# Weights split before the norm's products, the first maxima sent before the values, the last unit's sums inverted in place, one wait per max matmul

**Profiler page.** One profiled execution on the slowest core, in us unless ns is written; L12 is line 12 of the kernel. 1 busy time (PEld: TensorE's weight loads), 2 busy tenths in 40 slices (PEclk: granted clock), 3 DMA queues, 4 the chain that ended last, 5 costly groups with the idle time before them and its releaser, 6 DMA issues.

```text
span 3409.1 us, 53379 instructions
## 1 busy us (share of the span) xinstructions
PE 3282.6 (96%) x17904; PEld 1767.8 (52%) x17904; DVE 2610.2 (77%) x5570; ACT 1779.8 (52%) x2231; POOL 2266.3 (66%) x1679
## 2 busy tenths in 40 slices
PE   5998999999999999999999999999999999999996
PEld 4674555544555555545555555554455555555542
DVE  6887887777778778776878768786778778777783
ACT  4774445554554555554554555554554555555543
POOL 3224776676767766676767767676766767676773
PEclk7999999999999999999999999999999999999998
DMA  2223222211222212221222222221122212322120
GB/s 91 83 65 109 52 54 75 80 52 42 55 81 74 50 44 80 77 56 44 56 78 73 50 50 65 87 58 48 47 80 69 56 47 68 86 63 56 40 66 19
DMA packets 334674, 215.30 MB, mean 63 GB/s; under 512 B 178808, under 2 KB 279288, under 8 KB 333368
## 3 DMA queue, kind: packets, MB, share of 16 engines
q1 hardware_dynamic: 324896, 177.27, 20.4%
q10 hardware_dynamic: 9504, 34.61, 2.5%
HBM read 173.68 MB, written 37.03 MB: 62 GB/s over the span
## 4 chain that ended last, share of the span: by engine, by line
PE 86%; DVE 5%; ACT 4%; POOL 3%; issue 2%; DMA 1%; SPq 0%; ACTq 0%; POOLq 0%; DVEq 0%
PE sc L584 27%; PE pv L598 26%; PE mxp L568 10%; PE sc L545 8%; PE sc L616 3%; PE sc L606 2%; PE sc L623 2%; PE sc L630 2%; POOL acc L1215 1%; DVE q_lo L1067 1%; ACT q_hi L835 1%; PE sc L556 1%; PE sc L648 1%; PE sc L653 1%; DVE k_lo L1064 1%
## 5 line engine op out<-in xcount | busy, mean ns | idle before, releaser
L1215 POOL TENSOR_TENSOR acc<-acc,probs 128x512 f32<-128x512 f32 x1024 | 1426.2, 1399 | 491.5 <-ACT probs L884 392.0
L1077 DVE CUSTOM_DVE_ANT_0 junk<-mxp,c_all 128x512 f32<-128x512 f32 x2048 | 1326.4, 687 | 380.9 <-PE mxp L568 377.9
L884 ACT ACTIVATE probs<-sc 128x1024 f32<-128x1024 f32 x1024 | 1051.5, 1028 | 435.7 <-PE sc L584 371.7
L598 PE MATMUL pv<-probs,v_slot 128*64 128x512 f32 x4096 | 935.4, 598 | 0.0
L1096 DVE TENSOR_TENSOR acc<-acc,probs 128x512 f32<-128x512 f32 x512 | 779.6, 1523 | 64.2 <-POOL acc L1208 22.4
L1208 POOL TENSOR_TENSOR acc<-probs 128x512 f32<-128x512 f32 x256 | 324.7, 1290 | 348.0 <-ACT probs L884 348.0
L598 PEld LDWEIGHTS pv<-probs,v_slot 128*64 128x64 f32 x4096 | 271.3, 136 | 501.6 <-issue 499.1
L568 PE MATMUL mxp<-k_hi,q_hi 64*128 64x512 f32 x2048 | 481.9, 464 | 0.0
L584 PE MATMUL sc<-q_hi,k_hi 64*128 64x512 f32 x2048 | 444.4, 425 | 28.3 <-DVE k_lo L1064 13.9
L584 PE MATMUL sc<-q_row,k_row 64*128 64x512 f32 x2048 | 411.9, 391 | 9.1 <-DMA q_row<-m_hi 9.1
L584 PE MATMUL sc<-q_hi,k_lo 64*128 64x512 f32 x2048 | 411.4, 392 | 0.0
(11 more groups left out here) (197 smaller groups left out, 3403.5 us busy)
## 6 DMA issues: line engine op xcount, KB each, us to landing
c_all<-c_scratch SPq DMA_DIRECT2D x128, 512.0 KB, 4.0
v_scratch<-st_val ACTq DMA_DIRECT2D x64, 512.0 KB, 2.6
v_slot<-v_scratch SPq DMA_DIRECT2D x128, 256.0 KB, 3.6
rb<-reciprocal_scratch SPq DMA_DIRECT2D x128, 256.0 KB, 4.1
q_row<-m_hi SPq DMA_DIRECT2D x1024, 0.5 KB, 2.0
w_raw<-in_W_qkv SPq DMA_DIRECT2D x64, 128.0 KB, 2.8
hid<-route_scratch SPq DMA_DIRECT2D x8, 1024.0 KB, 7.0
w_raw<-in_W_r SPq DMA_DIRECT2D x64, 64.0 KB, 2.7
```

The source lines that it names most:

```text
L598: last = nc.tensor.matmul(pv[64 * h:64 * h + 64, :], v_slot[:, s, kt, 64 * h:64 * h + 64], probs[:, i, h, :], start=(kt == 0), stop=(kt == 7))
L884: nc.scalar.activation(probs[:, step % 4, :, :], sc[:, r:r + 2, :], ACT.Exp, scale=SCALE).then_inc(exp_done, 1)
L1077: nc.vector.tensor_tensor_reduce(junk[:, (at + h) % 3, :], mxp[:, (at + h) % 3, :], c_all[:, h, c * HALF:(c + 1) * HALF], -1.0, 3.0e38, AL ...
L1215: nc.gpsimd.tensor_tensor(acc[:, n % 2, half, h, :], acc[:, n % 2, half, h, :], probs[:, i, h, :], ALU.add).then_inc(add_done[half][h], 1)
```

**Old kernel.**

| what | value |
|---|---|
| median of 3 runs | 3407.29 us (3404.62 to 3409.88) |
| the profiled execution: its time, its span | 3410.85 us, 3409.1 us |
| TensorE (PE) busy | 3282.6 us, 96% of the span |
| VectorE (DVE) busy | 2610.2 us, 77% |
| GpSimd (POOL) busy | 2266.3 us, 66% |
| ScalarE (ACT) busy | 1779.8 us, 52% |
| chain that ended last | PE 86%, DVE 5%, ACT 4%, POOL 3% |

**Computes.**

```python
qkv = h @ W_qkv[i]
q, k, val = jnp.split(qkv, 3, axis=-1)          # 16 heads of 64
kr = (r @ W_r[i]).reshape(s_len, H, DH)
AC = jnp.einsum('bqhd,bkhd->bhqk', q + u, k)
BD = jnp.einsum('bqhd,khd->bhqk', q + v, kr)
prob = jax.nn.softmax((AC + BD) * inv_sqrt_d, axis=-1)
vec = jnp.einsum('bhqk,bkhd->bqhd', prob, val).reshape(b, s_len, H * DH)
h = layer_norm(h + vec @ W_o[i], ln1_g[i], ln1_b[i])
ff = jax.nn.relu(h @ W_ff1[i] + b_ff1[i]) @ W_ff2[i] + b_ff2[i]
h = layer_norm(ff, ln2_g[i], ln2_b[i])
...
x = x + s * g          # s: the four layers of the normalised x, g: the experts' gate
```

**Modification.** Four separate edits. (1) GpSimd splits the next unit's weights at the start of a unit's round 0, ahead of the norm's products of that round instead of behind them. (2) In the prologue the eleven max pairs follow the values 1 to 11 instead of 5 to 15, and the SyncE queue sends the rows of the first maxima ahead of the loads of the values instead of behind them. (3) The last unit's sums are no longer copied, spread by DMA, inverted and broadcast through DRAM: a matmul with ones writes each head's sums to its 64 partitions, VectorE takes the reciprocal of 128x512 out of PSUM and multiplies the weighted values itself. The first half of this is done behind rounds 2 and 3 of the last unit (its projection too), the second half in the tail. (4) The wait for the reductions ahead of a pair of max matmuls becomes one wait ahead of each matmul, for the reduction that read its own buffer.

```diff
+        last_mm, last_rec = sem("last_sums"), sem("last_reciprocals")
...
                 out += [("proj", 4 * (n + 1) + o) for o in ((0, 1), (2,), (3,), ())[r]]
             if r == 0 and n:
                 out.append(("sum", n - 1))
+            if r == 2 and n + 1 == UNITS:
+                out.append(("last", 0))
             if r == 3 and n:
                 out += [("op", 2 * n - 2), ("op", 2 * n - 1)]
+            if r == 3 and n + 1 == UNITS:
+                out.append(("op", 2 * n))
             out += extra
             return [(4 - len(out) + i, *use) for i, use in enumerate(out)]
 
...
-                    "v": v_ev, "b": ln_out}[kind], i + 1
+                    "v": v_ev, "b": ln_out, "last": last_rec}[kind], i + 1
...
 
 
         H_END = 4 + 4 * LAST
-        TAIL = [(0, "sum", UNITS - 1), (1, "op", 2 * UNITS - 2), (2, "op", 2 * UNITS - 1), (3, "t", H_END),
-                (M2, "t", H_END + 1), (0, "b", H_END), (1, "f1", 8 * LAST), (2, "f1", 8 * LAST + 1),
-                (3, "f1", 8 * LAST + 2), (PV, "f1", 8 * LAST + 3), (M2, "b", H_END + 1), (0, "f2", 2 * LAST),
-                (1, "f1", 8 * LAST + 4), (2, "f1", 8 * LAST + 5), (3, "f1", 8 * LAST + 6), (PV, "f1", 8 * LAST + 7),
+        TAIL = [(0, "last", 1), (M2, "t", H_END), (2, "op", 2 * UNITS - 1), (3, "t", H_END + 1),
+                (0, "b", H_END), (1, "f1", 8 * LAST), (2, "f1", 8 * LAST + 1), (3, "f1", 8 * LAST + 2), (PV, "f1", 8 * LAST + 3), (M2, "b", H_END + 1),
+                (0, "f2", 2 * LAST), (1, "f1", 8 * LAST + 4), (2, "f1", 8 * LAST + 5), (3, "f1", 8 * LAST + 6), (PV, "f1", 8 * LAST + 7),
                 (M2, "t", H_END + 2), (0, "f2", 2 * LAST + 1), (1, "b", H_END + 2), (2, "t", H_END + 3),
                 (3, "b", H_END + 3)]
 
...
             load_w(1)
             sp.wait_ge(row_ready, 5)
             load_k_rows(0)
+            max_rows(0, 0)
             load_v(0, 0)
             load_v(0, 1)
-            max_rows(0, 0)
             sp.wait_ge(gfin, 1)
             load_wo(0)
             load_ffn(0)
...
                 if s == LAST and p == 6:
                     results(0)
                     final_inputs(1)
-            spread_sums(UNITS - 1)
-            spread_reciprocals(UNITS - 1)
             results(1)
             sp.wait_ge(res_out, 64)
 
...
                 if t in (0, 4, 8):
                     pe.wait_ge(hi_done, 4 * m + 2 + t // 4)
                 at = 2 * (16 * m + t)
-                need(pe, mx_red, at - 1)
                 for h in range(2):
+                    need(pe, mx_red, at - 2 + h)
                     hs = slice(64 * h, 64 * h + 64)
                     last = nc.tensor.matmul(mxp[:, (at + h) % 3, :], q_hi[hs, s, half * HALF + j * 128:half * HALF + (j + 1) * 128],
                                             k_hi[hs, s, c * HALF:(c + 1) * HALF], start=True, stop=True)
...
                                             start=True, stop=True, tile_position=(0, 32 * g))
                 last.then_inc(sum_mm, 1)
 
+            def last_sums(half, dst):
+                for h in range(2):
+                    pe.wait_ge(add_done[half][h], 7 * UNITS)
+                    last = nc.tensor.matmul(dst[64 * h:64 * h + 64, :], ones[:, 0:64], acc[:, (UNITS - 1) % 2, half, h, :],
+                                            start=True, stop=True)
+                last.then_inc(last_mm, 1)
+
             def out_project(i, dst):
                 n, half = i // 2, i % 2
                 s, p = n // PAIRS, n % PAIRS
...
             def end_of_round(kind, i, dst):
                 if kind == "sum":
                     sums(i, dst)
+                elif kind == "last":
+                    last_sums(i, dst)
                 elif kind == "proj":
                     project(i, dst)
                 elif kind == "op":
...
                     pe.wait_ge(lo_done, i)
                 need(pe, v_ev, i - 3)
                 values(i, bank[V_FIRST[i % 4]])
-                if i >= 16 - FIRST_MAX:
-                    max_pair(0, i - 16 + FIRST_MAX)
+                if 0 < i <= FIRST_MAX:
+                    max_pair(0, i - 1)
             pe.wait_ge(lo_done, 4)
             pe.wait_ge(v_ev, 16)
 
...
                 need(dve, rec_out, 16 * (m - 1))
                 nc.vector.reciprocal(rcp[:, m % 2, :], rc[:, m % 2, :]).then_inc(rc_done, 1)
 
+            def last_normalise(half, src):
+
+                v = vec[:, (UNITS - 1) % 2, half * HALF:(half + 1) * HALF]
+                dve.wait_ge(last_mm, half + 1)
+                dve.wait_ge(norm_done, 2 * UNITS - 2)
+                nc.vector.reciprocal(rb[:, half, :], src).then_inc(last_rec, 1)
+                dve.wait_ge(last_rec, half + 1)
+                dve.wait_ge(pv_ev, 2 * UNITS - 1 + half)
+                nc.vector.tensor_tensor(v, v, rb[:, half, :], ALU.mult).then_inc(norm_done, 1)
+
             def head0_sums(n, r):
                 half = r // 2
                 for i in (2, 3):
...
                             lo_half(k, bank[where])
                         elif kind == "op":
                             add_projected(k, bank[where])
-            reciprocals(UNITS - 1)
-            for i in range(2):
-                add_projected(2 * UNITS - 2 + i, bank[1 + i])
+                        elif kind == "last":
+                            last_normalise(k, bank[where])
+            last_normalise(1, bank[0])
+            add_projected(2 * UNITS - 1, bank[2])
             for i in range(4):
                 ln_stats(H_END + i)
                 ln_norm(H_END + i)
...
             for n in range(UNITS):
                 s, p = n // PAIRS, n % PAIRS
                 for r in range(4):
+                    if n and r == 0 and n + 1 < UNITS:
+                        split_w(n + 1)
                     for i in norm_steps(n, r, 3):
                         norm_check(i)
                     for i in norm_steps(n, r, 5):
                         norm_scale(i)
-                    if n and r == 0 and n + 1 < UNITS:
-                        split_w(n + 1)
                     if r % 2 == 0:
                         first_sums(n, r, 0)
                         first_sums(n, r, 1)
...
                             more_sums(n, r, 1, i)
                     if s % 2 == 1 and s < LAST and (p, r) == (1, 3):
                         split_wv((s + 1) // 2)
-            for half in range(2):
-                normalise(2 * UNITS - 2 + half)
 
 # ---- launch: one core
 def position_encoding(np):
```

**Forecast.** The prediction took the kernel as bound by TensorE, busy 96% of the span, so only shortening its waits or the chain behind its last products counts. Terms -7 - 5 - 3 - 6 = -21 us gave 3386 us, range 3358 to 3398.

**Effect.** Change in run time: -0.56%.

| what | before | after |
|---|---|---|
| median | 3407.5 us | 3388.67 us (3386.34 to 3390.86) |
| ratio to before, 95% interval | | 0.9944 (0.9931 to 0.9957) |
| span of the profiled execution | 3409.1 us | 3386.9 us |
| PE, DVE, POOL, ACT busy | 96%, 77%, 66%, 52% | 97%, 77%, 67%, 52% |

The account below looks back on a forecast made before the run.

Parts of the forecast that it names:

- the start: TensorE's 8.8 us wait for the rows of the first maxima shrinks to some 1.5 us: -7 us.
- the weights: TensorE's three waits for split weights, 7.1 us, mostly go as GpSimd splits ahead of the norm's products: -5 us.
- the max products: Max pairs: first matmul may start a reduction earlier, second, which alone signals VectorE, waits for the same event: -3 us.
- the end: Last unit's sums to projection, 11.4 us before: VectorE inverts from PSUM, statistics begin some 6 us sooner: -6 us.
- The way to a slower kernel: Wait between the two matmuls of a max pair costs each of 1024 pairs 0.05 us: 3440 us; chance of slower 0.07.
- The way to a much faster one: Earlier first matmul of a max pair closes VectorE's 0.07 us gap at all 575 waits: another 40 us go.

**Why the prediction was right in its sum, and where two of its terms were wrong.**

Foretold were 3386 us, a gain of 21 us made of 7 at the start, 5 for the weights, 3 for the max products and 6 at the end. Measured were 3388.67 us, 18.8 us less than before (ratio 0.9944, 0.9931 to 0.9957). The main cause is not one edit but three, each of which shortened a wait on TensorE's path. With the early rows of the maxima undone alone the kernel took 8.2 us longer, with the two waits of a max pair made one again 8.6 us, with the last sums sent by DMA again 4.9 us; with the weights split late again it was 2.7 us shorter, within the noise. The two profiled executions show 6.8 us at the start, 5.5 over the 62 units between, and 6.5 at the end. Two of the four terms, the weights and the max products, were mis-sized in opposite directions; that they nearly made up for each other is luck.

- **The start was right.** The prediction read a single wait of 8.8 us for the rows of the first maxima, and kept 1.5 of it when they are sent ahead of the values. Afterwards it is 0.5 us: the rows are issued at 273.79 us, and the exact scores take them at 281.99.

```profile
273.79 5.92 SPq L363 DMA_DIRECT2D q_row<-m_hi  x8
...
280.55 0.50 PE L586 MATMUL sc<-q_hi,k_hi 64*128 64x512 f32 x2 [1.34 <-issue]
...
281.99 0.79 PE L586 MATMUL sc<-q_row,k_row 64*128 64x512 f32 x2 [0.48 <-DMA q_row<-m_hi]
```

  (Timeline of the kernel after; SPq is the queue that sends the rows.) The stage from the first value to the first unit's sums went from 85.1 to 78.3 us, and with this edit alone undone it took 84.5 us and the kernel 3396.86 us. The 7 us foretold were a little small: in the five other traces that have the edit the stage took 75.5 to 77.3 us.

- **The weights were wrong.** The prediction took three waits of TensorE, 7.1 us in all, for lost time, and gave 5 of them to the edit that splits the weights ahead of the norm's products. With the weights split behind them again, and nothing else changed, the kernel took 3385.99 us (ratio 0.9937, 0.9922 to 0.9951) and the 62 units 2972.7 us against 2972.8: the edit won nothing. GpSimd had a backlog, and behind the weights stood its first sums, VectorE's additions and the low part of q, for which the next scores wait. Putting the weights first made the projections 2.4 us earlier and TensorE's next wait, for the low part of q, 2.45 us longer (4.47 instead of 2.02, at the first of the three places). The step that failed was to count a wait as a gain without asking what the same engine owes TensorE next. What fills GpSimd there is the split of the value weights, 4.9 us: with the whole change, and this split moved to a place where GpSimd idled, the kernel took 3369.99 us (ratio 0.9893, 0.9878 to 0.9908), and TensorE's longest wait for the low part of q fell from 4.5 to 0.2 us.

- **The term for the max products was too small.** The prediction argued that the second matmul of a pair, which alone signals VectorE, waits for the same event as before, and allowed 3 us. With one wait per pair again the kernel took 3397.28 us (ratio 0.9968, 0.9955 to 0.9981) and its 62 units 7.9 us more; between the two kernels that split the weights behind the norm's products the difference is 5.6 us. Two things are seen in the traces. The weight loads of the max products wait for a reduction 399 times, 109.3 us, instead of 575 times, 190.7 us. And where VectorE goes straight from one pair to the next, which is at about half of the pairs, it gets from a pair's second reduction to the next pair's first in 0.673 us instead of 0.681 (the mean of some 500 such steps of 0.66 to 0.70 us, from the start times in the timelines): 4 us of the 5.6 to 7.9. The second matmul does wait for the same event as before. But its load, which no longer stands behind the first one's, starts 136 ns behind that reduction's read instead of 140, and VectorE's next reduction starts 535 ns behind the second matmul's start instead of 539 (means of these steps, before and after). So the step that failed is the size of this term: it left out that with one load and one matmul already under way the second is a few ns faster, at 500 pairs. The other 2 to 4 us are not explained.

- **The end was right, for the reasons given.** With the last sums copied, spread and inverted through DMA again, and nothing else changed, the kernel took 3393.56 us, 4.9 us more than with the change. Between the sums and their projection 5.4 us are left of 11.4, and from the sum copy of the unit before the last to the statistics it takes 39.6 us (3308.74 to 3348.32) instead of 45.7 (3324.39 to 3370.07). The reciprocal of 128x512 took 3.36 us, where 4 to 5 were estimated from the small one; that estimate doesn't follow from its own figures, 0.25 us for 16 elements with 0.08 of it fixed, which give (0.25 - 0.08) / 16 x 512 + 0.08 = 5.5 us. The two measured times would leave 0.15 us fixed. The bank that the first half's reciprocal holds, and that the last round's scores need, gives back 2.8 us, where about 2 were foretold: with those sums in another bank the last stage took 75.4 us instead of 78.2 (76.7 to 78.8 in the other traces with the old bank).

- **The way to a slower kernel** did not come: a wait between the two matmuls of a max pair does not cost 0.05 us a pair. The two halves of the array run apart (the scores behind such pairs take 0.45 to 0.59 us from the first half's start to the second's end, at 325 to 329 us of the timeline after, where 0.39 is usual), and no time is lost by it, since the second wait is the one that VectorE's reductions set in any case. The way to a much faster one, that VectorE's gap of 0.07 us closes, did not come either: it closed by 0.008 us.

**What to carry to other kernels.**

A wait in the profile names only the last thing that was missing. Before a reordering on the engine that it names is counted as a gain, follow that engine's queue to the next thing that the waiting engine needs from it: if the same load still lies ahead of that, the wait only changes its name, and what helps is to take load out of that place. A wait for two buffers, split into one for each, can pay a little even when its later half stays where it was: 5.6 to 7.9 us here, at a thousand pairs.

**What the runs showed of the hardware.**

VectorE's reciprocal costs 0.25 us for 128x16 and 3.36 us for 128x512, both float32 (the larger one out of PSUM), which is (3.36 - 0.25) / 496 = 6.3 ns for each further element of a partition; a product of the same 128x512 takes 0.69 us. The Trainium skill, in "VectorE: DVE Perf Modes", section "First, the fixed hardware budget", calls it an iterated divide with a repeat count of 8. Its section "Specifications" gives the engine's clock as 0.96 GHz. Taken as eight cycles an element, this would be an estimated 4.3 us for 512 elements; the measurement, 3.36 us, decides.

TensorE's clock can fall in a stage in one trace and not in another of nearly the same program. In the start stage, from the first value to the first unit's sums, the trace after has two stretches at about half of the clock (columns: PE, PEld, DVE, ACT, POOL busy us (instructions), granted clock, DMA share and GB/s):

```profile
262.00:265.00 3.00, 3.00 (x7) 1.22 (x6) 2.31 (x8) 0.60 (x1) 2.45 (x3) 0.52 0.47 183
282.00:285.00 3.00, 3.00 (x14) 2.41 (x16) 1.31 (x4) 1.06 (x2) 0.00 (x0) 0.50 0.68 248
```

In the kernel with the weights split late, whose first value starts 3.1 us later, the same places are at full clock:

```profile
265.10:268.10 3.00, 3.00 (x12) 1.52 (x10) 2.99 (x11) 1.20 (x2) 2.47 (x3) 1.00 0.46 183
285.10:288.10 3.00, 3.00 (x26) 2.32 (x22) 3.00 (x11) 2.46 (x3) 1.36 (x2) 1.00 0.29 113
```

The granted clock of 0.50 to 0.52 is the lower of the two levels, 1.2 GHz. Ahead of the first stretch the engine had been still for 1.5 us, then did one value chunk and one max pair before the clock fell; in the other trace it had been still for 1.5 us at the same place, and the clock did not fall. The time of the start stage goes with it: 78.3 us with both stretches, 77.3 us in the trace with one wait per pair, which has the second alone, and 75.5 to 75.9 us in the four traces that have the early rows and neither.
